# The opening and the end of a two-layer graph attention kernel, rebuilt

## What was changed

The rows of the first graph come in six pieces (1, 1, 2, 4, 4, 4 tiles) instead of four, ahead of all else on their queue; the first layer's weights come from ScalarE's queue, the second's after the rows. The lag between statistics and column copies is 4 tiles instead of 7, `rstd` goes in lots of 1, 3, 4, 4, 4, there are four column buffers, and every fourth tile's columns are copied by ScalarE. The column sums of the second layer's weights move into steps 8 to 11 of the first phase. The first block of `beta` is spread by a matmul of ones with a diagonal. The last two steps of the last phase go tile by tile, and each tile is finished and added on VectorE from PSUM and stored alone. Idle matmuls are put ahead of the opening (14) and behind the seam's (3).

```diff
-    LAG = 7
+    LEAD = 4
+    PIECES = (0, 1, 2, 4, 8, 12, 16)
+    LOTS = (1, 3, 4, 4, 4)
+    COLUMN_AT = {8: (0, 0), 9: (0, 1), 10: (1, 0), 11: (1, 1)}
+    TAIL = (STEPS - 2, STEPS - 1)
+    WARM_START = 14
+    WARM_SEAM = 3
...
# sync
-            residual(0, 0, 0)
-            residual(0, 0, 1)
-            weights(0, w_l0, a_l0)
-            residual(0, 0, 2)
-            residual(0, 0, 3)
-            weights(1, w_l1, a_l1)
+            for i in range(len(PIECES) - 1):
+                lead_rows(i)
+            with nc.allow_non_contiguous_dma(reason="rows of W and both halves of a for all partitions"):
+                sp.dma_start(wcat[:, 1, :, 0:F], w_l1.rearrange("(k p) o -> p k o", p=P)).then_inc(weights_in[1], 16)
+                sp.dma_start(a1_b, a_l1.partition_broadcast(P)).then_inc(weights_in[1], 16)
...
-            store(B - 1, (B - 1) % 2, NC - 1)
+            for i, t in enumerate(LAST):
+                sp.wait_ge(tail_out, i + 1)
+                sp.dma_start(out_rows[B - 1, :, TC * (NC - 1) + t, :],
+                             xres[:, (B - 1) % 2, TC * (NC - 1) + t, :]).then_inc(tail_stored, 16)
...
# gpsimd
-            for t in range(0, T, TC):
-                tile_rstd(0, t, TC)
-                if t == 0:
+            for i, lot in enumerate(LOTS):
+                tile_rstd(0, sum(LOTS[:i]), lot)
+                if i == 1:
                     adj_load(0, 0)
...
-            chunk_add(closing()[1], NC - 1)
...
# vector (reduce: fmax and diag now ahead of htot; arguments: f1_top now ahead of f2_rel)
             def lead_columns(t):
                 dve.wait_ge(h_turned, t + 1)
-                wait(dve, wh_done, t - 1)
-                wait(dve, lead_summed, t - 1)
-                nc.vector.tensor_copy(lead_col[t % 2], lead_h[t % 2][:, :, 0:P]).then_inc(hcol_made, 1)
-                dve.wait_ge(hcol_made, t + 1)
-                nc.vector.tensor_reduce(out=hsum[:, :, t], in_=lead_col[t % 2], axis=AX,
+                wait(dve, wh_done, t - LEAD + 1)
+                if t >= LEAD:
+                    dve.wait_ge(lead_summed, cols_dve(t - LEAD))
+                nc.vector.tensor_copy(lead_col[t % LEAD], lead_h[t % 2][:, :, 0:P]).then_inc(lead_cols_dve, 1)
+                dve.wait_ge(lead_cols_dve, cols_dve(t))
+                nc.vector.tensor_reduce(out=hsum[:, :, t], in_=lead_col[t % LEAD], axis=AX,
                                         op=ALU.add).then_inc(lead_summed, 1)
+            def lead_broadcast():
+                dve.wait_ge(beta_made, 1)
+                nc.vector.tensor_tensor(lead_diag, ident_f[:].unsqueeze(1).broadcast_to([P, TC, P]),
+                                        beta_c[:, 0:TC].unsqueeze(2).broadcast_to([P, TC, P]),
+                                        ALU.mult).then_inc(lead_diag_made, 1)
+            def tail_tile(i, t):
+                tile = TC * (NC - 1) + t
+                source = bank(NC - 1, t)
+                dve.wait_ge(tail_done, i + 1)
+                nc.vector.reciprocal(rden[:, t:t + 1], source[:, F:F + 1]).then_inc(tail_rden, 1)
+                dve.wait_ge(tail_exp, i + 1)
+                nc.vector.tensor_scalar(expy[:, t, :], expy[:, t, :], 1.0, -1.0, ALU.min, ALU.add).then_inc(tail_low, 1)
+                dve.wait_ge(tail_low, i + 1)
+                nc.vector.scalar_tensor_tensor(
+                    out=expy[:, t, :], in0=source[:, 0:F], scalar=rden[:, t:t + 1], in1=expy[:, t, :],
+                    op0=ALU.mult, op1=ALU.max).then_inc(tail_elu, 1)
+                dve.wait_ge(tail_elu, i + 1)
+                nc.vector.tensor_tensor(xres[:, last.parity, tile, :], xres[:, last.parity, tile, :], expy[:, t, :],
+                                        ALU.add).then_inc(tail_out, 1)
-            for t in range(T + LAG):
+            for t in range(T + LEAD):
                 if t < T:
                     rows_ready(first, t)
                     tile_stats(first, t)
                 if 1 <= t <= T:
                     stats_ready(first, t - 1)
                     tile_moments(t - 1)
-                if t == LAG - 1:
-                    weight_columns()
-                if t >= LAG:
-                    lead_columns(t - LAG)
-            dve.wait_ge(lead_summed, T)
+                if t == LEAD - 1:
+                    for k in range(K2):
+                        for i in range(2):
+                            weight_column(0, k, i)
+                if t == LEAD + 1:
+                    value_constants()
+                if t >= LEAD and not by_act(t - LEAD):
+                    lead_columns(t - LEAD)
+            dve.wait_ge(lead_summed, cols_dve(T - 1))
             reduce(0)
             arguments(0)
+            lead_broadcast()
+            for i in range(2):
+                edge_weights(first, 0, i)
             mean_rest(0, 0)
             for m in range(STEPS - REST_AT):
                 values_rest(0, m)
-            for i in range(2):
-                edge_weights(first, 0, i)
             program(dve, phase)
             last = closing()[1]
-            for q in range(NQ):
-                chunk_end(last, NC - 1, q)
+            for i, t in enumerate(LAST):
+                tail_tile(i, t)
...
# scalar (factors: beta_c now first, on its own semaphore beta_made)
+                act.dma_start(wcat[:, 0, :, 0:F], w_l0.rearrange("(k p) o -> p k o", p=P)).then_inc(weights_in[0], 16)
+                act.dma_start(g_full[:, 0, 0, :], a_l0.partition_broadcast(P)).then_inc(weights_in[0], 16)
             for t in range(T + 2):
                 if t < T:
                     tile_normalise(first, t)
+                if 1 <= t <= T and by_act(t - 1):
+                    lead_columns(t - 1)
                 if t >= 2:
                     tile_keep(first, t - 2, 1)
             factors(first)
             spread(first)
-            for m in range(STEPS - HIGH_AT):
+            values_high(0, 0)
+            edge_high(first, 0)
+            for m in range(1, STEPS - HIGH_AT):
                 values_high(0, m)
-            edge_high(first, 0)
             program(act, phase)
             last = closing()[1]
-            acc_keep(last, NC - 1)
-            for q in (2, 3):
-                chunk_scale(last, NC - 1, q)
+            for i, t in enumerate(LAST):
+                tail_tile(i, t)
...
# tensor (phase skips the steps in TAIL in the last phase)
+            def lead_broadcast():
+                pe.wait_ge(lead_diag_made, 1)
+                nc.tensor.matmul(lead_beta[:, 0:CH], ones[:], lead_diag, start=True,
+                                 stop=True).then_inc(lead_beta_done, 1)
+            def attend_tail(steps):
+                ph = closing()[1]
+                for i, s in enumerate(steps):
+                    pe.wait_ge(g_lo_made, STEPS * ph.p + s + 1)
+                for t in LAST:
+                    for s in steps:
+                        q = s % NQ
+                        for i in range(2):
...
+                    ins.then_inc(tail_done, 1)
             pe.wait_ge(consts_made, 2)
+            for _ in range(WARM_START):
+                nc.tensor.transpose(idle_bank[:, 0:P], ident_f[:], ident_f[:])
...
             spread(first)
+            for _ in range(WARM_SEAM):
+                nc.tensor.matmul(idle_bank[:, 0:CH], ones[:], lead_diag, start=True, stop=True)
             program(pe, phase)
+            attend_tail(TAIL)
```

More of the change, by code:

```diff
@@ L149, in gat_kernel, with by_act, cols_act, cols_dve @@
         lead_w = [acc[2 + t] for t in range(2)]
-        lead_col = [expy[:, i, :].rearrange("p (k i) -> p k i", k=K2) for i in range(2)]
-        setup_dma = sem("setup_dma")
+        lead_col = [expy[:, i, :].rearrange("p (k i) -> p k i", k=K2) for i in range(LEAD)]
+        a1_b = x_in[:, 0:2, :].rearrange("p k f -> p (k f)")
+        a1_used = x_in[:, 2:4, :].rearrange("p k f -> p (k f)")
+        lead_beta = acc_odd[0]
+        lead_diag = acc_sb[:, :, 0:P]
+        idle_bank = acc_odd[1]
+        def by_act(t):
+            return t % 4 == 3
+        def cols_act(t):
+            return sum(by_act(u) for u in range(t + 1))
+        def cols_dve(t):
+            return t + 1 - cols_act(t)
+        def piece(t):
+            return max(i for i, first in enumerate(PIECES) if first <= t)
+        weights_in = [sem(f"weights_in{n}") for n in range(2)]
         consts_made = sem("consts_made")
@@ L157, in gat_kernel @@
         adj_loaded = [sem(f"adj_loaded{c}") for c in range(NC)]
-        lead_loaded = [sem(f"lead_loaded{c}") for c in range(NC)]
+        lead_loaded = [sem(f"lead_loaded{i}") for i in range(len(PIECES) - 1)]
         res_loaded = [sem(f"res_loaded{c}") for c in range(NC)]
@@ L166, in gat_kernel @@
         lead_summed = sem("lead_summed")
+        lead_cols_dve = sem("lead_cols_dve")
+        lead_cols_act = sem("lead_cols_act")
+        lead_diag_made = sem("lead_diag_made")
+        lead_beta_done = sem("lead_beta_done")
+        beta_made = sem("beta_made")
```

(142 more changed lines are left out.)

## The computation

```python
def layer(x, adj, W, a):                       # x: 8 x 2048 x 256, adj: 8 x 2048 x 2048
    h = max(layernorm(x), 0)
    Wh = h @ W                                 # W: 256 x 256
    f1, f2 = Wh @ a[:256], Wh @ a[256:]
    e = leaky_relu(f1[:, :, None] + f2[:, None, :], slope 0.2)
    e = where(adj == 0, very negative, e)
    return softmax(e, axis=-1) @ Wh
x = x + layer(x, adj, L0_W, L0_a)
x = x + elu(layer(x, adj, L1_W, L1_a))
```

## Baseline

| what | us |
|---|---|
| median of three runs | 1899.74 |
| profiled execution: its own time | 1899.53 |
| its span in the trace | 1897.7 |
| first projection matmul starts | 19.14 |
| read of `beta_b`, 4.26 us long, starts | 44.17 |
| first attention matmul starts | 52.78 |
| last attention matmul (0.28 us) starts | 1884.97 |
| reciprocal (0.18) of the last chunk starts | 1885.71 |
| TensorE busy | 1834.0 (97%) |
| VectorE busy | 1612.3 (85%) |

### One profiled run, no edit

The page is one execution under the profiler, slowest core; times in us unless marked ns, Lnnn a source line. Parts: engine busy times, 40 slices in busy tenths (PEclk is TensorE's granted clock), DMA queues, the critical chain, the costliest instruction groups (busy, mean ns, idle before and its releaser), DMA issues.

```text
span 1897.7 us, 38784 instructions
## 1 busy us (share of the span) xinstructions
PE 1834.0 (97%) x14192; PEld 1772.2 (93%) x14192; DVE 1612.3 (85%) x2615; ACT 1248.7 (66%) x2993; POOL 735.7 (39%) x1115
## 2 busy tenths in 40 slices
PE   4899999999999999999999999999999999999997
PEld 3899999999999999999999999999999999999997
DVE  5969789797897978889698897988979888798996
ACT  4758667576666767657576675766758666676743
POOL 1634517245261633606345063541616326163000
PEclk9899999999999999999999999999999999999999
DMA  5652656565564663846637465474655737447442
GB/s 148 72 70 54 71 90 86 72 123 79 93 99 58 131 84 82 109 71 123 78 83 102 87 112 68 94 100 109 90 56 107 95 101 98 58 63 95 76 70 67
DMA packets 72189, 167.25 MB, mean 88 GB/s; under 512 B 5440, under 2 KB 51264, under 8 KB 63808
## 3 DMA queue, kind: packets, MB, share of 16 engines
q0 software_dynamic: 18432, 100.67, 45.2%
q1 hardware_dynamic: 53568, 64.11, 10.8%
HBM read 315.62 MB, written 16.91 MB: 175 GB/s over the span
## 4 chain that ended last, share of the span: by engine, by line
PE 73%; DVE 15%; issue 4%; POOL 4%; ACT 3%; DMA 1%; SPq 0%; DVEq 0%; POOLq 0%; ACTq 0%
PE acc L787 14%; PE acc L789 14%; PE acc L788 14%; PE ps_w L750 10%; DVE g_lo L426 6%; DVE g_full L411 6%; PE acc_odd L789 5%; PE acc_odd L787 5%; PE acc_odd L788 5%; PE ps_h L738 2%; POOL scaled L359 2%; PE acc L784 1%; PE acc L750 1%; ACT g_hi L649 1%; POOL rstd L356 1%
## 5 line engine op out<-in xcount | busy, mean ns | idle before, releaser
L787 PE MATMUL acc<-v_hi,g_hi 128*128 128x258 f32 x3072 | 889.2, 289 | 12.0 <-DVE g_lo L426 10.9
L789 PE MATMUL acc<-v_hi,g_lo 128*128 128x258 f32 x3072 | 870.0, 283 | 0.0
L788 PE MATMUL acc<-v_lo,g_hi 128*128 128x258 f32 x3072 | 867.9, 283 | 0.0
L426 DVE TENSOR_TENSOR g_lo<-g_full,g_hi 128x1024 fp32r<-128x1024 f32 x512 | 625.2, 1221 | 156.2 <-ACT g_hi L649 100.3
L411 DVE SCALAR_TENSOR_TENSOR g_full<-beta_b,r_col,adj_t 128x512 f32<-128x512 f32 x1024 | 741.6, 747 | 16.4 <-DMA beta_b<-beta_rows 2.4
L649 ACT ACTIVATE g_hi<-g_full 128x1024 fp32r<-128x1024 f32 x512 | 541.0, 1057 | 179.1 <-DVE g_full L411 175.5
L787 PEld LDWEIGHTS acc<-v_hi,g_hi 128*128 128x128 f32 x3072 | 581.3, 189 | 23.3 <-DVE g_lo L426 21.9
L788 PEld LDWEIGHTS acc<-v_lo,g_hi 128*128 128x128 f32 x3072 | 582.3, 190 | 0.9
L789 PEld LDWEIGHTS acc<-v_hi,g_lo 128*128 128x128 f32 x3072 | 581.0, 189 | 0.0
L372 POOL DMA_DIRECT2D xres<-expy x64 | 56.9, 889 | 697.8 <-DVE expy L494 375.5
L611 ACT ACTIVATE wh<-ps_w 128x258 f32<-128x258 f32 x240 | 92.6, 386 | 331.3 <-PE ps_w L750 331.3
(11 more groups left out here) (72 smaller groups left out, 1756.1 us busy)
## 6 DMA issues: line engine op xcount, KB each, us to landing
adj_t<-in_adj POOLq DMA_DIRECT2D x64, 1024.0 KB, 13.8
xres<-expy POOLq DMA_DIRECT2D x64, 512.0 KB, 5.3
xres<-in_x SPq DMA_DIRECT2D x32, 512.0 KB, 5.5
out_x<-xres SPq DMA_DIRECT2D x32, 512.0 KB, 3.4
beta_b<-beta_rows SPq DMA_DIRECT2D x16, 768.0 KB, 5.5
x_in<-in_x SPq DMA_DIRECT2D x96, 128.0 KB, 3.4
beta_b<-beta_rows SPq DMA_DIRECT2D x16, 256.0 KB, 4.2
wcat<-in_L_gnn_W SPq DMA_DIRECT2D x2, 256.0 KB, 6.9
```

The lines of the kernel that those rows point to most:

```text
L426: nc.vector.tensor_tensor(g_lo[:, s % GS, :, :], g_full[:, s % GF, :, :], g_hi[:, s % GS, :, :].bitcast(F32), ALU.subtract).then_inc(g_lo_ ...
L787: nc.tensor.matmul(bank(c, t)[:, 0:FW], hi, v_hi[:, kt, :], start=False, stop=False)
L788: nc.tensor.matmul(bank(c, t)[:, 0:FW], hi, v_lo[:, kt, :], start=False, stop=False)
L789: ins = nc.tensor.matmul(bank(c, t)[:, 0:FW], lo, v_hi[:, kt, :], start=False, stop=(kt == T - 1))
```

## Measured

About level: a run takes 0.27% less time than it did.

The changed kernel takes 1894.28 us, the median of seven runs (1893.98 to 1896.15), against 1899.74 before. The ratio is 0.9973 with a 95% interval of 0.9962 to 0.9985: 5.5 us gained, where 10 were forecast. The profiled execution took 1896.15 us, at the slow edge of those seven, with a span of 1894.4 us.

The account below looks back on a forecast made before the run. TensorE sets the pace between the first and last attention matmul, so only the opening and the end can pay. End 7, opening 2 and beta matmul 1 sum to 10 us, giving 1890 us, range 1883 to 1896.

Parts of the forecast that it names:

- The end saves 7 us: After the last attention matmul: tile-by-tile finishing and a quarter-size store leave 5.3 us instead of 12.45, saving 7 us.
- The first projection starts near 10 us: Opening: weights no longer wait behind other transfers, so the first projection starts near 10 us instead of 19.14.
- VectorE stands still about 3 us in each lot, and four tiles take near 7 us: Opening, lag 4: VectorE waits about 3 us at each lot's first column copy; four tiles take near 7 us, not 4.4.
- That leaves 2 us of gain in the opening: Opening: TensorE's pace would end the 16 tiles 9 us sooner; VectorE's waits eat most, leaving 2 us.
- The matmul for beta saves 1 us at the seam: Before the first attention matmul: avoids the 4.26 us read, but the first low part still queues; 1 us kept.
- The other side: Opening matmuls stay at doubled length (2.06 for 0.87); with a slower seam this cancels the end: 1900 us; same 0.06, slower 0.03.

## Looking back

### Why the prediction was right in sign, with a gain nearly twice too large

The main cause of the outcome: the rebuilt end saves 6.9 us (with the old end put back the kernel takes 1901.18 us instead of 1894.28), and the rebuilt opening and seam win nothing beside it: by the medians they cost about 1 us (between a gain of 0.2 and a loss of 3.2), since the lag of 4 tiles makes VectorE wait for its own lots. With the lag alone back at 7 the kernel takes 1886.66 us, 7.6 less.

- *The end saves 7 us.* Right, 6.9. After the last matmul the span goes on for 5.65 us; 5.3 had been reckoned. The last tile's sums come later than thought (3.4 us after the last matmul, not 2.4), and two tiles, not three, are finished before it, because VectorE takes each tile through reciprocal, the wait for the exponential and three operations in a row, 1.89 us a tile, while TensorE can finish one in twelve matmuls of 0.12, or 1.43 us. The quarter-size store, in return, took 1.7 us from issue to landing instead of the 2.9 allowed.
- *The first projection starts near 10 us.* Wrong: 13.81. The piece with tiles 2 and 3 landed only at 7.6, although the old kernel had its first four tiles at 5.0; the first layer's column sums ran from 8.46 to 10.27, and only behind them came the fourth moment that the second lot needed. The turn of tile 1, which stands ahead of the first projection in TensorE's list, had to wait for that lot (normalised from 12.68).
- *VectorE stands still about 3 us in each lot, and four tiles take near 7 us.* The mechanism was right: VectorE stood still for 3.15 to 3.18 us three times, and lots came 7.3, 7.5 and 8.7 us apart. In VectorE's list the moments of the next lot stand behind a column copy that waits for this one. The Trainium skill, "PSUM — Partial Sum Buffer", section "Engine vs sequencer instructions", says that the queues of ScalarE, VectorE and GpSimd are strictly first in, first out; the trace agrees, with the 3.15 us of standing still.
- *That leaves 2 us of gain in the opening.* This is the step that failed, a term mis-sized: the last copy-out came 3.9 us later than before instead of 2 earlier. That is 5.9 us off. The late start made 3.8 of it. The sum had a slip of 0.8: a gain of 9 less three times 2.6 (7 us a lot instead of 4.4) leaves 1.2, not 2. The rest lies in the lots, 23.4 us for the three instead of 21, and TensorE's clock has a part in it that the sum had no term for: the granted clock was 0.73 of full speed between 30 and 35 us, after TensorE had waited 2.4 us for the lot, and a tile's projection took 1.72 us there instead of 0.87 (after a wait of 2.05 us for the next lot it was 1.00). Over the whole opening a projection matmul took 452 ns in the mean, against 415 before. The lag decided it: with 7 tiles kept and the first projection no earlier than 13.06, the last copy-out started at 33.83, and the kernel took 13.4 us less than the old one of its session. If the parts add up, the opening and the seam then won about 6.5 us beside the 6.9 of the end, more than the 3 forecast for a lag of 4.
- *The matmul for beta saves 1 us at the seam.* Wrong in sign: from the last copy-out to the first attention matmul it was 13.75 us before and 14.8 after. The read from memory is off the path, but the broadcast matmul took 1.9 us, the product for the mean waited behind it, and the first low part of the edge weights stood behind the second remainder of the values (`v_lo`) in VectorE's list. With that low part moved ahead, the attention began 3.3 us sooner in the profiled execution, but TensorE then waited 2.5 us for the second low part, which came only 0.6 us sooner, and the median did not change (1894.55).
- *The other side*, that patchy work keeps TensorE slow and cancels the end at 1900 us, came true in part: the slowing is there (the 452 ns), the cancelling is not.

So the total of 10 us was made of one right term (7) and two that should have been about -1 together instead of +3. The time lies inside the range, near its slow bound, because the end carries it.

### What to carry to other kernels

When one in-order engine both feeds a chain (here the statistics) and drains it (the column copies), look at whether the lag between the two in its list covers the latency of the chain for a whole lot: here, with lots of four and 3.2 us from the last moment to the first copy, 4 tiles were too few, and 7 saved 7.6 us. No lag between 4 and 7 was tried. An opening is judged by when its last tile leaves, not by when its first one starts: here the start moved 5.3 us earlier and the last copy 3.9 us later. At an end without further work, finishing tile by tile and storing each cut what follows the last matmul from 12.45 to 5.65 us, and the 6.9 us by the medians are all of that difference.

### What the runs showed of the hardware that was not expected

- A smaller piece did not always land sooner. The two pieces of 128 KB landed 3.0 us after their issue (the median of the two), but the 256 KB with tiles 2 and 3 landed 6.0 us after its issue at 1.65, with the first weights on ScalarE's queue at the same time; the old kernel's first 512 KB, issued at 0.74, were there 5.0 us into the span. What held the 256 KB was not tried.
- Fourteen idle transposes (3.25 us from 1.81) did not carry the clock to the projections: the granted clock was 0.50 of full speed between 10 and 15 us, the lower of its two levels, and the first tile's projection took 1.72 us. It took 1.72 us with the lag of 7 as well, where the record gives 1.00 for that stretch, so over a stretch with few matmuls the granted clock is to be read together with their length. The three idle matmuls at the seam ended near 52.4, and the first attention matmuls, at 57.69, again came 0.21 to 0.22 us apart instead of 0.12.
- The share of the opening run at half clock differs between executions of kernels that differ only later: between 15 and 20 us the granted clock was 0.60 in the changed kernel and 0.94 in the one with the old end, with the same opening; the mean projection matmul was 452 and 429 ns. Why it falls out so differently was not tried.
